# One gather chunk of 48 fetched row by row by the sync engine, in loops of 12 blocks

## The chip, the cores and the metric

The kernel runs on one core of one Trainium2 chip. Its metric is device time in microseconds, the median of several executions. A core has TensorE (PE, matrix products), VectorE (DVE), ScalarE (ACT), GpSimd (POOL), and the sync engine (SP), which here only waits and issues transfers. Sixteen DMA engines move the data that any of them asks for.

## What is computed

The reference is a small graph network over 6,250 nodes with 256 features and 206,250 edges sorted by destination. Two of its layers sum over edges:

```
agg = segment_sum(edge_weight[:, None] * x[src], dst)                     # layer 1
agg = segment_sum(messages(x[src], edge_attr_4, edge_attr_10), dst)       # layer 2
```

Both need, for every edge, the row of 256 floats (1 KB) of its source node, out of a table of nodes in HBM. Between the two lie a matrix product with two batch normalisations, a residual and a layer normalisation; behind them lies a last product.

## The kernel before

`build` runs six stages one after another: `prepare`, `sweep` for layer 1 (table `g_tab`), `second_product`, `between`, `sweep` for layer 2 (table `h2_tab`), `output`. The two calls of `sweep` are most of the time and are what the change touches.

A sweep goes over 403 blocks of 512 edges (`REAL_SB`), padded to 408 (`SB`). The 512 edges of a block lie as 4 chunks of 128, one edge to a partition. `m.rows` has 4 slots (`SLOTS`) of 4 chunks each. In a block:

- GpSimd (L574 to L583) waits until the block that used the slot before, four blocks back, has been summed, and issues 4 indirect DMAs (L581). Each gathers 128 rows of 1 KB, one to a partition, with the 128 indices in a column of `m.idx`. The completion adds 16 to `rows_landed[a]`.
- TensorE (L590 on) waits for the slot's 16 x 4 (L605), multiplies each chunk by a selection matrix (L611, one matmul call for each of the 4 chunks, which is two records of the trace) and raises `sums_ready`. In layer 1 it also computes the radial network (L598, L618) and the degrees (L625), and in both it transposes the sums (L632 or L637).
- ScalarE (L652 to L657) copies the sums out of PSUM; VectorE (L669 to L712) makes the next selection matrix and adds the transposed sums into a window of the accumulator in SBUF, at a column that it loads from SBUF into a register (L691, `value_load`).
- SP refills the indices (L557), and in layer 1 the edge embeddings (L554), a "half" of 4 blocks at a time. It waits for the half's last block (L553, L556), issues the transfer, and that is all it does in a sweep.

The loop on each engine is unrolled over `UNROLL` = 8 blocks (2 halves of 4 slots), 51 turns. One pass over the blocks (`rounds`) is enough for these inputs. Engines meet at semaphores only; each executes its own instructions in the order written. Only GpSimd uses the software queue q0; SP's transfers use the hardware queue q1.

Of the kernel before, what the change touches and what calls it, by code (L numbers as in the profile page):

```python
# [20 lines left out]
P = 128  # L21
J = 4
SB_EDGES = P * J
SLOTS = 4
HALVES = 2
UNROLL = HALVES * SLOTS
REAL_SB = -(-E // SB_EDGES)
STEPS = -(-REAL_SB // UNROLL)
SB = STEPS * UNROLL
W = 32  # L30
PAIRS = -(-N // (2 * P))
NPAD = PAIRS * 2 * P
# [28 lines left out]
class Memory:  # L61


    def __init__(self, nc, ctx):
        def sb(name, shape, dt=f32):
            return ctx.enter_context(nc.sbuf_tensor(name, shape, dt))
# [24 lines left out]
        more = part(2 * 2 * D).rearrange("p (b t f) -> p b t f", b=2, t=2)  # L91
        self.rows = sb("rows", [P, SLOTS, J, D])
        self.idx = sb("idx", [P, HALVES, SLOTS * J], i32)

        tiles = self.rows[:, :, :, :].rearrange("p a (c t) f -> p (a c) t f", c=2)
        self.tile_a, self.tile_b = tiles[:, 0:4], tiles[:, 4:8]
# [80 lines left out]
def at(i, *steps):  # L177

    return isinstance(i, int) and i in steps
# [317 lines left out]
            nc.gpsimd.memset(m.deg, 0.0)  # L497


def superblocks(nc, eng, m, body, peel_last=False):  # L500

    rounds = eng.value_load(m.rounds_i[0:1, 0:1], min_val=1, max_val=KROUND)
    with eng.Fori(0, rounds) as r:
        def step(i, u):
            gathers = len(range(u % SLOTS, REAL_SB, SLOTS))
            body(r * SB + i * UNROLL + u, i * UNROLL + u, u, r * STEPS + i, r * gathers + HALVES * i + u // SLOTS)
        with eng.Fori(0, STEPS - peel_last) as i:
            for u in range(UNROLL):  # L510
                step(i, u)
        if peel_last:
            for u in range(UNROLL):
                step(STEPS - 1, u)


def sweep(nc, m, layer, table, idx_rows, emb_rows):


    first = layer == 1  # L520
# [2 lines left out]
    with ctx:  # L523
        idx_landed = sems(nc, ctx, *(f"{tag}idx_landed{h}" for h in range(HALVES)))
        emb_landed = sems(nc, ctx, *(f"{tag}emb_landed{h}" for h in range(HALVES)))
        rows_landed = sems(nc, ctx, *(f"{tag}rows_landed{a}" for a in range(SLOTS)))
        (sel_ready, sums_ready, sums_sb, sumsT_ready, added, hid_ready, hid_sb, rad_ready, rad_sb, chain,
         mask_ready) = sems(nc, ctx, *(tag + n for n in (
             "sel_ready", "sums_ready", "sums_sb", "sumsT_ready", "added", "hid_ready", "hid_sb", "rad_ready",
# [8 lines left out]
        sums_out = [(m.agg_sb0 if first else m.agg_sb)[0:width, b, :] for b in range(2)]  # L538
        accs = m.agg3 if first else m.acc
        padding = range(REAL_SB, SB)  # L540

        @block.sync
        def _(sp):
            for h in range(HALVES):
                sp.sem_inc(idx_landed[h], 16)
                if first:
                    sp.sem_inc(emb_landed[h], 16)

            def refill(g, half, h):

                if first:
                    sp.wait_ge(hid_ready, g + 1)
                    sp.sem_inc(mark_s, 1)  # L553
                    sp.dma_start(m.emb[0:J * EMB, h, :], emb_rows[bass.ds(half, 1), :, :].rearrange("h k e -> k (h e)")).then_inc(emb_landed[h], 16)  # L554
                sp.wait_ge(sums_ready, g + 1 + SLOTS)
                sp.sem_inc(mark_s, 1)  # L556
                sp.dma_start(m.idx[:, h, :], idx_rows[bass.ds(half, 1), :, :].rearrange("h p s -> p (h s)")).then_inc(idx_landed[h], 16)  # L557
            rounds = sp.value_load(m.rounds_i[0:1, 0:1], min_val=1, max_val=KROUND)
            with sp.Fori(0, rounds) as r:
                with sp.Fori(0, STEPS) as i:  # L560
                    for h in range(HALVES):
                        refill(r * SB + i * UNROLL + SLOTS * h + SLOTS - 1, HALVES * i + HALVES + h, h)
            rounds = sp.value_load(m.rounds_i[0:1, 0:1], min_val=1, max_val=KROUND)
            for h in range(HALVES):
                for landed in (idx_landed, emb_landed)[:1 + first]:
                    sp.wait_ge(landed[h], rounds * (16 * STEPS) + 16)
                    sp.sem_inc(mark_s, 1)

        @block.gpsimd
        def _(pool):  # L570
            def step(g, t, u, n, f):
                if at(t, *padding):
                    return
                h, a = u // SLOTS, u % SLOTS  # L574
                if a == 0:
                    pool.wait_ge(idx_landed[h], 16 * n + 16)
                    pool.sem_inc(mark_p, 1)
                pool.wait_ge(sums_ready, g + 1)
                pool.sem_inc(mark_p, 1)
                for j in range(J):  # L580
                    pool.indirect_dma_start(out=m.rows[:, a, j, :], out_offset=None, in_=table,  # L581
                                            in_offset=bass.IndirectOffsetOnAxis(ap=m.idx[:, h, J * a + j:J * a + j + 1], axis=0)
                                            ).then_inc(rows_landed[a], 16)  # L583
            superblocks(nc, pool, m, step, peel_last=True)

        @block.tensor
        def _(pe):
            pe.sem_inc(sums_ready, SLOTS)

            def step(g, t, u, n, f):  # L590
                b, h, a = u % 2, u // SLOTS, u % SLOTS
                if first:
                    if a == 0:
                        pe.wait_ge(emb_landed[h], 16 * n + 16)
                    pe.wait_ge(hid_sb, g + SLOTS - 1)
                    pe.sem_inc(mark_pe, 1)
                    for q in range(2):
                        last = nc.tensor.matmul(hidden[b][:, P * q:P * (q + 1)], m.fc1[0:J * EMB, P * q:P * (q + 1)],  # L598
                                                m.emb[0:J * EMB, h, P * a:P * (a + 1)], start=True, stop=True)
                    last.then_inc(hid_ready, 1)  # L600
                if at(t, *padding):
                    pe.wait_ge(idx_landed[h], 16 * n + 16)
                    pe.sem_inc(mark_pe, 1)
                else:
                    pe.wait_ge(rows_landed[a], 16 * J * (f + 1))  # L605
                pe.wait_ge(sel_ready, g + 1)
                pe.wait_ge(sums_sb, g + SLOTS - 1)
                pe.sem_inc(mark_pe, 1)
                for j in range(J):
                    sel = m.sel0[:, b, j, :] if first else m.sel[:, b, j, :, :].rearrange("p c n -> p (c n)")  # L610
                    last = nc.tensor.matmul(sums[b], sel, m.rows[:, a, j, :], start=(j == 0), stop=(j == J - 1))  # L611
                last.then_inc(sums_ready, 1)
                if first:
                    pe.wait_ge(hid_sb, g + SLOTS + 1)
                    pe.wait_ge(rad_sb, g + 1)
                    pe.sem_inc(mark_pe, 1)
                    for q in range(2):
                        last = nc.tensor.matmul(radial[b][:, 2 * q:2 * q + 2], m.hid[:, b, q, :], m.fc2[:, :],  # L618
                                                start=True, stop=True)
                    last.then_inc(rad_ready, 1)  # L620
                pe.wait_ge(added, g + 1)
                pe.sem_inc(mark_pe, 1)
                if first:
                    for j in range(J):
                        nc.tensor.matmul(sumsT[b][:, 2 * W:3 * W], m.ones_b[:, :], m.maskb[:, b, j, :],  # L625
                                         start=(j == 0), stop=(j == J - 1))
                pe.wait_ge(sums_sb, g + SLOTS + 1)
                pe.sem_inc(mark_pe, 1)
                if first:

                    for k in range(2):
                        last = nc.tensor.transpose(sumsT[b][:, W * k:W * (k + 1)], sums_out[b][:, P * k:P * (k + 1)],  # L632
                                                   m.ident[0:W, 0:W])
                else:

                    for q, (_, (col, _)) in enumerate(PARTS[:4]):
                        last = nc.tensor.transpose(m.ps[2 + b][:, P * q:P * (q + 1)],  # L637
                                                   sums_out[b][:, MUL * col:MUL * (col + 2)], m.ident[:, :])
                last.then_inc(sumsT_ready, 1)
            superblocks(nc, pe, m, step, peel_last=True)  # L640

        @block.scalar
        def _(act):
# [1 line left out]
            if first:  # L645
                act.sem_inc(hid_sb, SLOTS)

            def step(g, t, u, n, f):
                b = u % 2
                if first:  # L650
                    act.wait_ge(hid_ready, g + 1)
# [383 lines left out]
                act.wait_ge(out_s[b], 16 * len(range(b, PAIRS, 4)))  # L1035


def build(nc, x, idx_rows, dst_rows, emb_rows, out, **w):
    ctx = ExitStack()
    with ctx:  # L1040
        m = Memory(nc, ctx)
        prepare(nc, m, w, x, idx_rows, dst_rows, emb_rows)
        sweep(nc, m, 1, m.g_tab, idx_rows, emb_rows)
        second_product(nc, m, w)
        between(nc, m)
        sweep(nc, m, 2, m.h2_tab, idx_rows, emb_rows)
        output(nc, m, out)


# [65 lines left out]
```

## Time and profile before

| | us |
|---|---|
| median of 3 runs (4409.34 to 4419.04) | 4411.48 |
| the profiled execution, its own time | 4414.49 |
| its span | 4412.7 |
| PE busy | 3342.2 (76%) |
| POOL busy | 3143.2 (71%) |
| DVE busy | 1179.3 (27%) |
| ACT busy | 716.1 (16%) |

The span is the time from the first to the last instruction in the trace. Busy time counts compute instructions and, for POOL, the generation of descriptors for an indirect DMA; waits, register operations and SP's issues of transfers are not in it. Matmuls overlap in the array and their ends are modelled, so that a high busy share of PE does not say that PE sets the pace.

### The profile page before, as it was taken

Reading aid. Unit: us, or ns where it says so; the run is one execution under the profiler, and the core shown is the slowest. Engines: PE = TensorE matmul, PEld = TensorE weight load, DVE = VectorE, ACT = ScalarE, POOL = GpSimd, SP = SyncE. Lnnn points to the kernel's source line nnn. Section 1 sums busy time; section 2 is a strip of 40 time slices with the busy share of each in tenths; the row PEclk is TensorE's granted clock in tenths of the full one; section 3 lists DMA queues with packets and bytes.
Section 4 is the critical chain, followed back from the end, with each engine's and each line's share of the span. In section 5 each row is a group of like instructions: output and inputs, shape, how many; then the busy total and the mean of one; then the engine's idle time right before and its main releaser. Section 6 shows DMA issues by size and latency. Waiting matters only on the chain. (4 is left out here: it accounts for less than half of the span.)

```text
span 4412.7 us, 60377 instructions
## 1 busy us (share of the span) xinstructions
PE 3342.2 (76%) x14986; PEld 2130.1 (48%) x14986; DVE 1179.3 (27%) x3804; ACT 716.1 (16%) x1969; POOL 3143.2 (71%) x3274
## 2 busy tenths in 40 slices
PE   6888888888888888888746666666666666666668
PEld 5454454544444444545424444444444444444447
DVE  6122122212122122212462222222222222222223
ACT  5111111111111111111250000000000000000000
POOL 3777777777777777777237777777777777777771
PEclk9778778778788777877868888888887878788789
DMA  7333333333333333333443333333333333333335
GB/s 242 108 109 110 109 110 109 109 109 109 109 109 109 110 109 110 109 110 109 130 138 104 105 104 105 104 105 104 105 104 105 104 104 105 103 105 105 104 104 146
DMA packets 246354, 496.01 MB, mean 112 GB/s; under 512 B 86095, under 2 KB 137185, under 8 KB 246201
## 3 DMA queue, kind: packets, MB, share of 16 engines
q0 software_dynamic: 154752, 422.78, 32.3%
q1 hardware_dynamic: 84942, 66.54, 5.1%
q10 hardware_dynamic: 6636, 6.40, 0.4%
q8 instruction: 11, 0.18, 0.0%
q14 instruction: 13, 0.11, 0.0%
HBM read 462.83 MB, written 32.67 MB: 112 GB/s over the span
## 5 line engine op out<-in xcount | busy, mean ns | idle before, releaser
L581 POOL DMA_INDIRECT rows<-h_tab,idx x1612 | 1543.8, 958 | 496.7 <-issue 434.6
L581 POOL DMA_INDIRECT rows<-g_tab,idx x1612 | 1529.5, 949 | 493.4 <-issue 422.4
L611 PE MATMUL bank<-rows,sel 128*128 128x256 f32 x3264 | 1105.1, 498 | 409.6 <-DMA rows<-h_tab,idx 402.7
L611 PE MATMUL bank<-rows,big 128*32 128x256 f32 x3264 | 1084.7, 493 | 261.4 <-DMA rows<-g_tab,idx 220.7
L611 PEld LDWEIGHTS bank<-rows,sel 128*128 128x128 f32 x3264 | 776.5, 249 | 628.6 <-issue 493.9
L611 PEld LDWEIGHTS bank<-rows,big 128*32 128x32 f32 x3264 | 409.5, 136 | 753.5 <-issue 605.2
L637 PE MATMUL bank<-ident,agg_sb 128*128 128x128 f32 x1632 | 277.9, 297 | 277.5 <-ACT agg_sb L657 277.5
L637 PEld LDWEIGHTS bank<-ident,agg_sb 128*128 128x128 f32 x1632 | 185.0, 149 | 475.0 <-issue 475.0
L699 DVE TENSOR_TENSOR coef<-big,bank 128x16 f32 x408 | 69.8, 171 | 1250.1 <-PE bank L618 1250.1
L656 ACT ACTIVATE agg_sb<-bank 128x64 f32<-128x64 f32 x408 | 91.0, 223 | 1856.1 <-PE bank L611 1856.1
L710 DVE TENSOR_TENSOR big<-big,bank 128x32 f32 x408 | 76.8, 188 | 1173.1 <-PE bank L637 1173.1
L618 PEld LDWEIGHTS bank<-fc,big 128*128 128x128 f32 x1632 | 243.2, 214 | 227.8 <-issue 227.8
L657 ACT ACTIVATE big<-bank 32x256 f32<-32x256 f32 x408 | 152.0, 372 | 1179.4 <-PE bank L611 1179.4
L598 PE MATMUL bank<-big 40*128 40x128 f32 x1632 | 315.5, 318 | 23.5 <-issue 23.2
L678 DVE TENSOR_TENSOR sel<-maskf,coef 128x512 f32<-128x512 f32 x409 | 283.4, 693 | 58.1 <-DVE maskf L669 0.2
L618 PE MATMUL bank<-fc,big 128*128 128x2 f32 x1632 | 278.2, 275 | 0.0
L598 PEld LDWEIGHTS bank<-big 40*128 40x128 f32 x1632 | 233.4, 204 | 43.5 <-issue 26.7
L712 DVE TENSOR_TENSOR big<-big,bank 128x96 f32 (+1 forms) x816 | 221.4, 271 | 54.9 <-PE bank L632 13.2
L652 ACT ACTIVATE big<-bank 128x256 f32<-128x256 f32 x408 | 156.3, 383 | 490.1 <-PE bank L598 490.1
L669 DVE TENSOR_TENSOR maskb<-iota,rel 128x128 bf16<-128x128 f32 x409 | 119.7, 293 | 264.9 <-issue 264.9
L669 DVE TENSOR_TENSOR maskf<-iota,rel 128x128 f32<-128x128 f32 x409 | 120.8, 295 | 252.8 <-issue 252.8
L657 ACT ACTIVATE agg_sb<-bank 128x256 f32<-128x256 f32 x408 | 154.3, 378 | 0.0
(99 smaller groups left out, 1419.2 us busy)
## 6 DMA issues: line engine op xcount, KB each, us to landing
rows<-g_tab,idx POOLq DMA_INDIRECT x1612
rows<-h_tab,idx POOLq DMA_INDIRECT x1612, 2.7
big<-in_emb_rows SPq DMA_DIRECT2D x102, 80.0 KB
xh_tab<-rows SPq DMA_DIRECT2D x25, 256.0 KB, 2.2
g_tab<-rows SPq DMA_DIRECT2D x25, 256.0 KB, 2.5
big<-xh_tab SPq DMA_DIRECT2D x5, 1280.0 KB, 13.9
x_tab<-rows SPq DMA_DIRECT2D x25, 256.0 KB, 2.1
h_tab<-rows SPq DMA_DIRECT2D x25, 256.0 KB, 2.2
```

The source lines that it names most:

```text
L581: pool.indirect_dma_start(out=m.rows[:, a, j, :], out_offset=None, in_=table, in_offset=bass.IndirectOffsetOnAxis(ap=m.idx[:, h, J * a + j ...
L598: last = nc.tensor.matmul(hidden[b][:, P * q:P * (q + 1)], m.fc1[0:J * EMB, P * q:P * (q + 1)], m.emb[0:J * EMB, h, P * a:P * (a + 1)], st ...
L611: last = nc.tensor.matmul(sums[b], sel, m.rows[:, a, j, :], start=(j == 0), stop=(j == J - 1))
L618: last = nc.tensor.matmul(radial[b][:, 2 * q:2 * q + 2], m.hid[:, b, q, :], m.fc2[:, :], start=True, stop=True)
L637: last = nc.tensor.transpose(m.ps[2 + b][:, P * q:P * (q + 1)], sums_out[b][:, MUL * col:MUL * (col + 2)], m.ident[:, :])
L652: nc.scalar.activation(m.hid[:, b, :, :], hidden[b].rearrange("p (q e) -> p q e", q=2), ACT.Silu, scale=EMB ** -0.5).then_inc(hid_sb, 1)
L656: nc.scalar.activation(sums_out[b][:, D:D + MUL], sums[b][:, MUL:2 * MUL], ACT.Copy)
L657: nc.scalar.activation(sums_out[b][:, 0:D], sums[b], ACT.Copy).then_inc(sums_sb, 1)
L669: nc.vector.tensor_tensor(mask, m.iota[:, :].unsqueeze(1).to_broadcast([P, J, W]), rel.unsqueeze(2).to_broadcast([P, J, W]), ALU.is_equal) ...
L678: nc.vector.tensor_tensor(m.sel[:, b], mask.unsqueeze(2).to_broadcast([P, J, 4, W]), c.unsqueeze(3).to_broadcast([P, J, 4, W]), ALU.mult). ...
L710: nc.vector.tensor_tensor(window, window, m.ps[2 + b][:, P:P + W], ALU.add)
L712: nc.vector.tensor_tensor(window, window, new, ALU.add).then_inc(added, 1)
```

## The change

`HALVES` goes from 2 to 3, so a turn has 12 blocks and there are 34 turns (408 blocks as before). In turns 0 to 32 the last chunk (j = 3) of the last block (u = 11) is no longer gathered by GpSimd: it issues 47 indirect DMAs in such a turn in place of 48. The last turn keeps all its gathers. SP brings the 128 rows of that chunk instead, into a new tile `fetched` of 128 x 256 floats, by 128 DMAs of one row each. Their addresses come from indices of nodes that SP loads into registers, 32 by one call, from a new input `single_rows` in HBM. Four semaphores (one for each 32 partitions) count the rows. TensorE waits for the four ahead of the fourth matmul of block 11, and uses `m.fetched` there.

In the order written, a turn of SP is: wait until block 11 of the turn before has been summed (it was the last to use `fetched`), fetch 64 rows, refill half 0, fetch 64 rows, refill halves 1 and 2. The counts of landed gathers are no longer the same in every slot, so `superblocks` works them out from `gathers_of`.

```diff
-HALVES = 2
+HALVES = 3
 UNROLL = HALVES * SLOTS
...
+FETCHED = {UNROLL - 1: 0}
+GROUP = 32
...
+        self.fetched = sb("fetched", [P, len(FETCHED), D])
...
+def gathers_of(t):
+
+    return 0 if t >= REAL_SB else J - (t % UNROLL in FETCHED and t < SB - UNROLL)
...
+        unfetched = range(SB - UNROLL, SB)
+
+        def fetch(eng, q, i, at0, n):
+
+            _, nodes = nc.values_load_multi_w_load_instructions(
+                single_rows[bass.ds(i * len(FETCHED) + q, 1), at0:at0 + n], engines=[eng.engine], min_val=0, max_val=N - 1,
+                skip_runtime_bounds_check_because="indices of nodes lie below the number of nodes by kind")
+            for p, node in enumerate(nodes):
+                eng.dma_start(m.fetched[at0 + p:at0 + p + 1, q, :], table[bass.ds(node, 1), :]).then_inc(
+                    fetch_landed[q][(at0 + p) // GROUP], 16)
...
+            def refills(r, i, halves):
+                for h in halves:
+                    refill(r * SB + i * UNROLL + SLOTS * h + SLOTS - 1, HALVES * i + HALVES + h, h)
+
             with sp.Fori(0, rounds) as r:
-                with sp.Fori(0, STEPS) as i:
-                    for h in range(HALVES):
-                        refill(r * SB + i * UNROLL + SLOTS * h + SLOTS - 1, HALVES * i + HALVES + h, h)
+                with sp.Fori(0, STEPS - 1) as i:
+                    sp.wait_ge(sums_ready, r * SB + i * UNROLL + SLOTS)
+                    sp.sem_inc(mark_s, 1)
+                    fetch(sp, 0, i, 0, GROUP)
+                    fetch(sp, 0, i, GROUP, GROUP)
+                    refills(r, i, range(0, 1))
+                    fetch(sp, 0, i, 2 * GROUP, GROUP)
+                    fetch(sp, 0, i, 3 * GROUP, GROUP)
+                    refills(r, i, range(1, HALVES))
+                refills(r, STEPS - 1, range(HALVES))
...
-                for j in range(J):
+                for j in range(J if at(t, *unfetched) or u not in FETCHED else J - 1):
                     pool.indirect_dma_start(out=m.rows[:, a, j, :], out_offset=None, in_=table,
...
-                    pe.wait_ge(rows_landed[a], 16 * J * (f + 1))
+                    pe.wait_ge(rows_landed[a], 16 * f)
...
                 for j in range(J):
+                    rows = m.rows[:, a, j, :]
+                    if j == J - 1 and u in FETCHED and not at(t, *unfetched):
+                        for landed in fetch_landed[FETCHED[u]]:
+                            pe.wait_ge(landed, 16 * GROUP * (s + 1))
+                            pe.sem_inc(mark_pe, 1)
+                        rows = m.fetched[:, FETCHED[u], :]
...
-                    last = nc.tensor.matmul(sums[b], sel, m.rows[:, a, j, :], start=(j == 0), stop=(j == J - 1))
+                    last = nc.tensor.matmul(sums[b], sel, rows, start=(j == 0), stop=(j == J - 1))
```

## Rows read from the trace of the kernel before

**Rows 1.** The page, busy time by engine, and the chain that ended last.

```profile
PE 3342.2 (76%) x14986; PEld 2130.1 (48%) x14986; DVE 1179.3 (27%) x3804; ACT 716.1 (16%) x1969; POOL 3143.2 (71%) x3274
...
PE 1%; DVE 0%; issue 0%; DVEq 0%
```

**Rows 2.** Groups by line: busy us, mean ns | idle before and what ended it.

```profile
L581 POOL DMA_INDIRECT rows<-h_tab,idx x1612 | 1543.8, 958 | 496.7 <-issue 434.6 <-PE bank L611 62.2
L581 POOL DMA_INDIRECT rows<-g_tab,idx x1612 | 1529.5, 949 | 493.4 <-issue 422.4 <-PE bank L611 70.7 <-DMA idx<-in_idx_rows 0.3
```

**Rows 3.** Timeline of POOL in sweep 2: start us, us, instruction, idle before it.

```profile
2314.54 0.94 POOL L581 DMA_INDIRECT rows<-h_tab,idx  x1 [0.30 <-issue]
2315.79 0.95 POOL L581 DMA_INDIRECT rows<-h_tab,idx  x1 [0.30 <-PE bank L611]
2317.04 0.95 POOL L581 DMA_INDIRECT rows<-h_tab,idx  x1 [0.30 <-issue]
```

**Rows 4.** Waits of all engines: us in total, times, longest.

```profile
PE bank L611 <- DMA rows<-h_tab,idx: 402.7, 310, 16.1
PE bank L611 <- DMA rows<-g_tab,idx: 220.7, 173, 5.9
POOL rows L581 <- PE bank L611: 132.8, 436, 0.3
```

**Rows 5.** Waits of SP's queue.

```profile
SPq L556 <- PE bank L611: 2245.6, 204, 26.0
SPq L553 <- PE bank L598: 1627.4, 102, 24.9
```

**Rows 6.** Line 554, SP's instructions for one refill of embeddings: ns min/median/max, starts.

```profile
L554 SPq FUSED_REGOPS  x102: 52/55/60, 133.9 to 2150.8; - x102
L554 SPq MOVE big<-in_emb_rows x102: 29/29/29, 134.0 to 2150.9; - x102
L554 SPq DMA_DIRECT2D big<-in_emb_rows x102: 312/312/384, 134.1 to 2150.9; - x102
```

**Rows 7.** Line 557, the same for one refill of indices.

```profile
L557 SPq FUSED_REGOPS  x204: 42/46/65, 135.8 to 4349.3; - x102
L557 SPq MOVE idx<-in_idx_rows x204: 29/29/29, 135.9 to 4349.4; - x102
L557 SPq DMA_DIRECT2D idx<-in_idx_rows x204: 332/342/382, 135.9 to 4349.5; - x102
```

**Rows 8.** Line 554 in the stretch 1034.2 to 1035, and its DMA in the timeline.

```profile
L554 SPq FUSED_REGOPS  x1: 52/52/52, 1034.4 to 1034.4; - x1
...
1034.55 0.31 SPq L554 DMA_DIRECT2D big<-in_emb_rows  x1
```

**Rows 9.** Timeline of SP at the kernel's start, issues with fixed addresses.

```profile
0.76 0.43 SPq L286 DMA_DIRECT2D rows<-in_x  x1
1.25 0.45 SPq L260 DMA_DIRECT2D big<-in_w1T  x1
1.75 0.42 SPq L261 DMA_DIRECT2D eps_w<-in_eps  x1
```

**Rows 10.** Line 691, the load of one register from SBUF, on VectorE's sequencer.

```profile
L691 DVEq TENSOR_LOAD <-base_i x816: 299/305/328, 110.2 to 4347.9; - x164
L691 DVEq FUSED_REGOPS  x816: 190/190/204, 110.5 to 4348.3; - x164
```

**Rows 11.** Line 560, SP's loop, and line 578, a register operation of POOL.

```profile
L560 SPq FUSED_REGOPS  x102: 128/133/162, 108.8 to 4320.1; - x102
L560 SPq ALU_OP  x102: 32/33/33, 157.1 to 4349.9; - x102
L560 SPq COMPARE_BRANCH  x102: 40/45/50, 157.2 to 4349.9; - x102
...
L578 POOLq ALU_OP  x704: 32/32/35, 111.0 to 4311.8; - x176
```

**Rows 12.** Line 557 in the stretch 3000 to 3100: issue to landing.

```profile
DMA to landing us min/median/max: 1.6/1.7/1.7
```

**Rows 13.** Line 611, the matmuls on gathered rows in sweep 2.

```profile
L611 PE MATMUL bank<-rows,sel x3264: 378/454/767, 2302.3 to 4348.9; 128*128 128x256 f32 x192
```

**Rows 14.** DMA queues: packets, MB, share of 16 engines' span.

```profile
q0 software_dynamic: 154752, 422.78, 32.3%
q1 hardware_dynamic: 84942, 66.54, 5.1%
```

More of the change, by code:

```diff
@@ L506, in step @@
         def step(i, u):
-            gathers = len(range(u % SLOTS, REAL_SB, SLOTS))
-            body(r * SB + i * UNROLL + u, i * UNROLL + u, u, r * STEPS + i, r * gathers + HALVES * i + u // SLOTS)
+            mates = range(u % SLOTS, UNROLL, SLOTS)
+            a_round = sum(gathers_of(t) for t in range(u % SLOTS, SB, SLOTS))
+            so_far = sum(gathers_of(v if not at(i, STEPS - 1) else SB - UNROLL + v) for v in mates if v <= u)
+            body(r * SB + i * UNROLL + u, i * UNROLL + u, u, r * STEPS + i,
+                 r * a_round + i * sum(gathers_of(v) for v in mates) + so_far, r * (STEPS - 1) + i)
         with eng.Fori(0, STEPS - peel_last) as i:
@@ L514, in superblocks, with sweep @@
                 step(STEPS - 1, u)
-def sweep(nc, m, layer, table, idx_rows, emb_rows):
+def sweep(nc, m, layer, table, idx_rows, emb_rows, single_rows):
     first = layer == 1
@@ L526, in sweep @@
         rows_landed = sems(nc, ctx, *(f"{tag}rows_landed{a}" for a in range(SLOTS)))
+        fetch_landed = [sems(nc, ctx, *(f"{tag}fetch_landed{q}_{k}" for k in range(P // GROUP))) for q in range(len(FETCHED))]
         (sel_ready, sums_ready, sums_sb, sumsT_ready, added, hid_ready, hid_sb, rad_ready, rad_sb, chain,
@@ L570, in _, with step @@
         def _(pool):
-            def step(g, t, u, n, f):
+            def step(g, t, u, n, f, s):
                 if at(t, *padding):
@@ L588, in _, with step @@
             pe.sem_inc(sums_ready, SLOTS)
-            def step(g, t, u, n, f):
+            def step(g, t, u, n, f, s):
                 b, h, a = u % 2, u // SLOTS, u % SLOTS
@@ L646, in _, with step @@
                 act.sem_inc(hid_sb, SLOTS)
-            def step(g, t, u, n, f):
+            def step(g, t, u, n, f, s):
                 b = u % 2
@@ L1035, in _, with build @@
                 act.wait_ge(out_s[b], 16 * len(range(b, PAIRS, 4)))
-def build(nc, x, idx_rows, dst_rows, emb_rows, out, **w):
+def build(nc, x, idx_rows, dst_rows, emb_rows, single_rows, out, **w):
     ctx = ExitStack()
@@ L1042, in build @@
         prepare(nc, m, w, x, idx_rows, dst_rows, emb_rows)
-        sweep(nc, m, 1, m.g_tab, idx_rows, emb_rows)
+        sweep(nc, m, 1, m.g_tab, idx_rows, emb_rows, single_rows)
         second_product(nc, m, w)
         between(nc, m)
-        sweep(nc, m, 2, m.h2_tab, idx_rows, emb_rows)
+        sweep(nc, m, 2, m.h2_tab, idx_rows, emb_rows, single_rows)
         output(nc, m, out)
@@ L1091 @@
         "idx_rows": halves_again(superblocked(src).reshape(-1, SLOTS, P, J).swapaxes(1, 2).reshape(-1, P, SLOTS * J)),
+        "single_rows": superblocked(src)[:, :, J - 1, 0].reshape(STEPS, UNROLL, P)[:, list(FETCHED)].reshape(-1, P),
         "dst_rows": dst4.reshape(SB, SB_EDGES),
```

## The prediction

> **What bounds the kernel now.** I read the busy shares first. PE has the largest, 76%, POOL 71% [rows 1]; the chain that ended last covers only the last stage (1% of the span, PE in `output`) and says nothing of the sweeps, so it is put aside. Next the groups by line: in each sweep POOL issues 1,612 indirect DMAs. Busy time plus the idle time before them is 1543.8 + 496.7 = 2040.5 us in sweep 2 and 1529.5 + 493.4 = 2022.9 us in sweep 1 [rows 2], together 4063.4 of 4412.7 us. The idle part is not slack: the timeline shows 0.95 us of work and 0.30 us before the next, without end, and the 0.30 is the same whether "issue" or a matmul ended it [rows 3]. The waits agree: POOL's 436 waits on PE never last over 0.3 us, while PE stands 402.7 + 220.7 us before rows that have not landed [rows 4]. So a sweep runs at POOL's pace of 1.255 us a gather in sweep 1 and 1.266 in sweep 2 (the sums above over 1,612), in spite of PE's higher share. Twelve blocks, 48 gathers, take 60.2 and 60.8 us, 60.5 on average. SP is nearly free: it waits 2245.6 + 1627.4 us [rows 5].
>
> **What it removes.** One gather in 48, in 33 turns of two sweeps: 33 x (1.255 + 1.266) = 83.2 us off POOL. If nothing else came late, a turn would last 47 gathers, 59.0 or 59.5 us, 59.3 on average, and the time would be 4414.5 - 83 = 4331 us. I work from the profiled execution's own 4414.49 us, 3 us above the median of the runs.
>
> **What it adds: SP's turn.** 128 DMAs and the loads of 128 indices come onto SP in each of 66 turns. The rows are wanted by the fourth matmul of block 11; the fetch of the next turn may not begin before that matmul is done, since there is one `fetched` tile. So from one end of block 11 to the next SP's work is in series with itself: start, 64 rows, refill, 64 rows, landing, matmul. POOL's 59.3 us is the cover; what SP's circle lasts beyond it is paid whole. POOL can run at most four blocks ahead and then stands, because block 15's slot is that of block 11.
>
> The price of one fetched row. The nearest rows are SP's own refills, also with a start address out of registers. Such an issue is a FUSED_REGOPS (46 to 55 ns), a MOVE (29) and the DMA instruction (312 for the embeddings, 342 for the indices) [rows 6, 7]. They don't overlap: the register work begins at 1034.4 and the DMA at 1034.55 [rows 8], 0.15 us for 0.081 us of instructions, so some 0.03 us lies between one and the next; DMAs with fixed addresses follow each other at 0.49 and 0.50 us, of which 0.43 to 0.45 is the instruction [rows 9]. No row has a DMA of one partition. It has fewer descriptors, but 312 ns for 40 partitions and 342 for 128 say that most of the price does not go with the size. I take 0.312 + 0.046 + 0.029 + 3 x 0.03 = 0.48 us, 128 x 0.48 = 61.4 us.
> Bounds: below, one plain register operation (32 ns [rows 11]) in place of two and two gaps: 0.312 + 0.032 + 0.06 = 0.404, or 51.7 us. Above, 0.342 + 0.060 + 0.029 and three gaps of 0.05 as with fixed addresses: 0.58, or 74.4 us.
>
> The price of the loads. Four loads of 32 registers from HBM; the trace has only loads of a single register from SBUF, 305 ns each [rows 10]. Lower bound: a load costs that whatever its length, 4 x (0.305 + 0.03) = 1.3 us. Upper: each of the 128 values costs a full load, 128 x 0.335 = 43 us. I take 1.3 us, since the call names 32 values and the nearest row is of one load instruction; whether the reads inside it overlap no row can tell, and this is my weakest step, so the other answer is a rival with a large chance.
>
> The rest of the circle: half 0's refill in its middle, 0.48 us in sweep 2 and twice that in sweep 1, 0.7; ahead of the next fetch the index refill of half 2, which also waits for block 11, and the loop's own instructions (0.033 + 0.045 + 0.133 [rows 11]), together 0.7; landing of the last row 1.7 us [rows 12]; the two records of the fourth matmul, 2 x 0.454 = 0.9 [rows 13]. Refill 1 and the embeddings of refill 2 lie beside the landing. Sum: 61.4 + 1.3 + 0.7 + 0.7 + 1.7 + 0.9 = 66.7 us.
>
> That is 7.4 us over POOL's 59.3 and 6.2 over the 60.5 of now. 66 x 6.2 = 409 us. In the last turn of each sweep POOL begins three blocks ahead and nothing fetches: some 10 us back each, 20. **Forecast: 4414.5 + 409 - 20, about 4805 us**, slower. Its own range goes from 0.44 us a row (circle 61.6, 4465 us) to the upper bound of the row's price (circle 79.7, 66 x 19.2 = 1267 us, 5660).
>
> **What costs nothing.** Twelve blocks in a turn in place of eight: the same 408 blocks, fewer branches, on engines that wait for POOL (as long as it bounds). The four more waits on PE come once in 12 blocks, and PE now stands 220.7 / 403 = 0.55 us a block before rows in sweep 1, 1.0 in sweep 2 [rows 4]; if SP bounds, it waits there anyway. The index refill of half 0 comes after 64 rows, some 33 us into the turn, and POOL wants it at 59. The DMA engines: q1's packets took 5.1% of 16 engines' time for 84,942, 42 ns each, q0's 32.3% [rows 14]. Were every row cut into 16 packets, 8,448 rows would take 135,168 x 42 ns = 5.7 ms of 70.6 ms, 8%, on engines that are 32.3 + 5.1 = 37% busy. A slower gather could cost something: bounded by 0, and by the difference between the sweeps' 1.255 and 1.266 us for 3,158 gathers, 35 us. I take none.
>
> **The rivals.**
> 1. *SP keeps up: faster.* For it: every term of mine above the floor is an allowance, and with 0.404 us a row the circle is 51.7 + 1.3 + 4.0 = 57.0 us, under POOL's 59.3. It decides from 0.42 us a row (54 us of issues), and 0.43 is even with now. A one-row DMA that issues in 0.25 us would be enough. Against it: no SP issue with a register address in the trace is that short. Time: 4331, with up to 35 us of slower gathers 4366.
> 2. *The reads inside a load go one after another.* For it: of the 305 ns of a load of one, a plain register operation explains 33, so 0.27 is the trip; nothing shows trips overlapping. 128 x 0.27 = 34.8 us in place of 1.3: circle 100.2, 66 x 39.7 = 2620 us more, 7015 us. With shorter trips less, down to the forecast. Against it: the row is one load's whole handling, and part of 0.27 may be paid once.
> Beside this stands a rule: the Trainium skill, Runtime: NRT & Kernel Launch, Instruction fetch mechanics, states about 200 ns for each register even in bulk, as each load is a round trip to HBM. By it the loads would be an estimated 25.6 us a turn and the time an estimated 6400 us. No row of this trace has a load of more than one register.
> 3. *No effect:* the circle is by chance within 0.2 us of 60.8, which with the 20 us of the last turns gives 4414.
>
> **Numbers.** Chances: forecast 0.36, rival 1 0.33, rival 2 0.28, rival 3 0.03. The forecast's lower bound of the row's price gives 0.01 of it to faster: faster by over 0.2% 0.34 (9 us, about what a measurement of this kernel tells from no change), within it 0.03, slower 0.63. The range for 8 times in 10 has to take in both signs: from 4320 (rival 1) to 6700, which leaves out about the upper half of rival 2.
>
> **What would show it.** SP's issues of `fetched`: if they start 0.48 us apart, the price is right; above 0.42 SP decides. Its TENSOR_LOADs: 0.3 us, or 6 to 9 us each. PE's wait ahead of the fourth matmul of block 11: about 7 us a turn in the forecast, 41 in rival 2, none in rival 1. POOL's waits on PE: now 0.3 us at the longest, then one of several us in each turn; in rival 1 still 0.3. A gather that stays at 0.95 us shows the DMA term right. I am wrong outright if POOL still runs without a gap.

## The result and the profile after

The changed kernel takes 5722.49 us (median of 4 runs, 5720.41 to 5730.64) beside 4413.15 us for the kernel before. The ratio is 1.297, with a 95% interval of 1.295 to 1.299: 1309 us slower. The forecast was slower by 391 us. The direction held, but the size was missed by a factor of 3.3: the cover that the work had was right, and the price of the work under it was not. 5722 lies outside the forecast's own range, 4465 to 5660, in which only the row's price varied and the loads stayed at 1.3 us. It lies in the wide one, 4320 to 6700, because rival 2 stretched it upwards.

The groups of the page after that answer to [rows 2], with the matmuls that read the fetched tile (busy us, mean ns | idle before, and what ended it):

```profile
L614 POOL DMA_INDIRECT rows<-h_tab,idx x1579 | 1520.2, 963 | 1167.5 <-PE bank L650 713.4
L614 POOL DMA_INDIRECT rows<-g_tab,idx x1579 | 1501.3, 951 | 1181.8 <-PE bank L650 738.4
...
L650 PE MATMUL bank<-fetched,sel 128*128 128x256 f32 x66 | 39.4, 700 | 988.9 <-DMA fetched<-h_tab 988.9
...
L650 PE MATMUL bank<-fetched,big 128*32 128x256 f32 x66 | 34.0, 619 | 914.5 <-DMA fetched<-g_tab 914.5
```

A gather still costs 951 and 963 ns (949 and 958 before), and there are 66 fewer. But GpSimd, which never waited for a matmul beyond its usual 0.30 us, now stands 1451.8 us before them. PE stands 1903.4 us before the fetched rows, in 66 waits, 28.8 us each, while its waits on gathered rows shrink from 623 to 292 us. TensorE's mean granted clock is lower over the span, 0.738 beside 0.807, but its busy time is not longer (3145.8 us beside 3342.2), and what its matmuls wait for is rows: the clock is not what lengthens the turn. The waits of all engines, as in [rows 4]:

```profile
POOL rows L614 <- PE bank L650: 1451.7, 263, 22.1
PE bank L650 <- DMA fetched<-h_tab: 988.9, 33, 31.6
PE bank L650 <- DMA fetched<-g_tab: 914.5, 33, 30.6
```

And SP's own, which were 2245.6 and 1627.4 us [rows 5], are almost gone. SP is now the engine that doesn't wait:

```profile
SPq L578 <- PE bank L650: 104.9, 72, 15.2
SPq L575 <- PE bank L631: 35.8, 3, 13.5
```

One turn in SP's timeline (start us, us; a group of DMAs with the time between them is one line):

```profile
1003.57 31.90 SPq L561 DMA_DIRECT2D fetched<-g_tab  x64
1035.75 0.29 SPq L576 DMA_DIRECT2D big<-in_emb_rows  x1
1036.40 0.36 SPq L579 DMA_DIRECT2D idx<-in_idx_rows  x1
1042.00 31.46 SPq L561 DMA_DIRECT2D fetched<-g_tab  x64
1073.73 0.29 SPq L576 DMA_DIRECT2D big<-in_emb_rows  x1
1074.37 0.36 SPq L579 DMA_DIRECT2D idx<-in_idx_rows  x1
1075.00 0.29 SPq L576 DMA_DIRECT2D big<-in_emb_rows  x1
1075.86 0.36 SPq L579 DMA_DIRECT2D idx<-in_idx_rows  x1
1084.38 32.30 SPq L561 DMA_DIRECT2D fetched<-g_tab  x64
```

From first row to first row are 80.8 us, where twelve blocks took 60.5 before. 66 turns x 20.3 us are 1340; the last turn of each sweep, which fetches nothing, gives some of it back (the prediction put that at 20 us), which leaves about the 1309. Each group of 64 hides a load in its middle, and two empty stretches show the others: 1036.76 to 1042.00 and 1076.22 to 1084.38. By line, SP's instructions of the fetch (ns min/median/max, first and last start):

```profile
L557 SPq TENSOR_LOAD <-in_single_rows_ptr x264: 1000/1145/1735, 110.9 to 5596.2; - x132
L557 SPq FUSED_REGOPS  x264: 37/37/48, 112.0 to 5597.4; - x132
L557 SPq ALU_OP  x264: 38/42/63, 112.0 to 5597.5; - x132
L557 SPq TENSOR_LOAD <-in_single_rows x264: 3337/3622/4152, 112.1 to 5597.5; - x132
...
L561 SPq FUSED_REGOPS  x8448: 37/37/48, 115.7 to 5614.0; - x197
L561 SPq MOVE fetched<-g_tab x4224: 29/29/38, 115.8 to 2767.8; - x192
L561 SPq DMA_DIRECT2D fetched<-g_tab x4224: 224/225/324, 115.8 to 2767.9; - x192
```

A row is 37 + 29 + 225 ns and the time between, cheaper than I took it. A load is two instructions, not one: first 1.145 us for the pointer to the table, then 3.62 us for the 32 registers. With the operations between they are 5.0 us, four times a turn.

### The profile page after: what moved, and what is told of

Its sections match the earlier page's. It is cut to its first block and busy times, and to the rows that moved or that the text cites. A ratio compares the mean times of both kernels' runs of the same rounds, so it can differ in the third digit from the quotient of the medians.

```text
span 5721.9 us, 86547 instructions
## 1 busy us (share of the span) xinstructions
PE 3145.8 (55%) x14986; PEld 2058.7 (36%) x14986; DVE 1182.7 (21%) x3804; ACT 694.5 (12%) x1952; POOL 3091.3 (54%) x3208
## 5 line engine op out<-in xcount | busy, mean ns | idle before, releaser
L614 POOL DMA_INDIRECT rows<-h_tab,idx x1579 | 1520.2, 963 | 1167.5 <-PE bank L650 713.4
L614 POOL DMA_INDIRECT rows<-g_tab,idx x1579 | 1501.3, 951 | 1181.8 <-PE bank L650 738.4
L650 PE MATMUL bank<-rows,sel 128*128 128x256 f32 x3198 | 946.7, 448 | 211.9 <-DMA rows<-h_tab,idx 210.4
L650 PE MATMUL bank<-rows,big 128*32 128x256 f32 x3198 | 969.9, 457 | 81.6 <-DMA rows<-g_tab,idx 81.4
L650 PEld LDWEIGHTS bank<-rows,sel 128*128 128x128 f32 x3198 | 683.5, 225 | 363.5 <-issue 261.0
L650 PE MATMUL bank<-fetched,sel 128*128 128x256 f32 x66 | 39.4, 700 | 988.9 <-DMA fetched<-h_tab 988.9
L650 PEld LDWEIGHTS bank<-rows,big 128*32 128x32 f32 x3198 | 373.7, 127 | 505.2 <-issue 304.7
L650 PE MATMUL bank<-fetched,big 128*32 128x256 f32 x66 | 34.0, 619 | 914.5 <-DMA fetched<-g_tab 914.5
L650 PEld LDWEIGHTS bank<-fetched,sel 128*128 128x128 f32 x66 | 16.6, 312 | 1001.2 <-issue 1001.2
L631 PE MATMUL bank<-big 40*128 40x128 f32 x1632 | 336.5, 334 | 4.8 <-issue 4.5
```

The source lines that it names most:

```text
L650: last = nc.tensor.matmul(sums[b], sel, rows, start=(j == 0), stop=(j == J - 1))
```

## The experiments

Each kernel is the changed one with the edit shown, except where it says otherwise.

**One load a turn.** The registers of the first 32 serve all four groups.

```diff
-                    fetch(sp, 0, i, 0, GROUP)
+                    nodes = load(sp, 0, i, 0, GROUP)
+                    fetch(sp, 0, i, 0, GROUP, nodes)
...
-                    fetch(sp, 0, i, 3 * GROUP, GROUP)
+                    fetch(sp, 0, i, 3 * GROUP, GROUP, nodes)
```

> Indices are loaded once a turn (32 registers) and used for all four groups of 32 rows, so that 96 rows of the fetched chunk are not the right ones; all 128 transfers stay. Theory A, SP's instructions in series set the turn (128 rows x 0.42 us, four loads of 5.0 us, about 2.8 us before the loop's first instruction, 4 us of refill, landing and matmul): three loads fewer take 15 us off each of 66 turns, 5722 - 990 = 4730 us. Theory B, the loads are hidden and what takes the time is the traffic of 128 small transfers, in landing or in slower gathers: no change, 5722. Theory C, loads are short but each waits for the transfers before it to drain: then the one load left takes about 20 us and the time stays near 5700.

4329.02 us, ratio 0.980 (0.978 to 0.983): 1393 us less than with four loads. B and C fall. A named the right cause but missed by 400 us, since the edit took away more than three loads. Line 565 of this kernel:

```profile
L565 SPq DMA_DIRECT2D fetched<-g_tab x4224: 224/228/328, 115.8 to 2055.8; - x192
...
L565 SPq FUSED_REGOPS  x2112: 37/37/43, 115.7 to 4171.9; - x192
```

2,112 register operations for 8,448 rows: an address is worked out once for a register and reused by the other three groups. Without the operation a row costs (20.94 - 0.23) / 63 = 0.33 us, with it 0.414 (below), so 96 rows a turn lose 8.2 us. Then the circle is 80.8 - 15 - 8.2 = 57.6 us, under the 59.3 of GpSimd, and it is hidden: PE waits 4.3 us for fetched rows in the whole kernel. The edit was not the clean one that I took it for.

**Fixed addresses**, no loads:

```diff
-            for p, node in enumerate(nodes):
-                eng.dma_start(m.fetched[at0 + p:at0 + p + 1, q, :], table[bass.ds(node, 1), :]).then_inc(
+            for p, node in enumerate(range(at0, at0 + n)):
+                eng.dma_start(m.fetched[at0 + p:at0 + p + 1, q, :], table[node:node + 1, :]).then_inc(
```

> All 128 transfers of one row, but from fixed addresses: no loads and no register work, so the fetched rows are not the right ones. Theory A: 128 x 0.27 = 35 us on SP, far under GpSimd's 59.3 us a turn, and the loop is short enough that no instructions are fetched anew: GpSimd sets the pace, 4413 - 83 = 4330 us. Theory B, the traffic of small transfers costs by itself: well above 4330, up to 5700.

4327.26 us, ratio 0.980 (0.977 to 0.983), as by theory A. The 128 rows brought here are the same in every turn, so this run alone says little of scattered ones; the last run below, with the real rows, does.

**No fetch**, and no wait for it:

```diff
-                    fetch(sp, 0, i, 0, GROUP)
-                    fetch(sp, 0, i, GROUP, GROUP)
-                    refills(r, i, range(0, 1))
-                    fetch(sp, 0, i, 2 * GROUP, GROUP)
-                    fetch(sp, 0, i, 3 * GROUP, GROUP)
-                    refills(r, i, range(1, HALVES))
+                    refills(r, i, range(HALVES))
...
-                        for landed in fetch_landed[FETCHED[u]]:
-                            pe.wait_ge(landed, 16 * GROUP * (s + 1))
```

> Turns of 12 blocks, 47 gathers in a turn, no fetch at all and no wait for it; the matmul reads a tile of zeros in place of the chunk. Theory A: the gain alone, 4413 - 83 = 4330 us, and the same as with 128 transfers from fixed addresses to within 10 us. Theory B: 4330 here, but much less than with the transfers.

4332.04 us, ratio 0.981 (0.978 to 0.984). So 66 gathers fewer are worth 83 us, as worked out from [rows 2], and 8,448 transfers of one row cost nothing measurable as traffic: with and without them the time is the same to within 5 us. Theory B is gone; what costs is SP's own time, for its loads and issues.

**Turns of 12 blocks alone**, in the kernel before:

```diff
-HALVES = 2
+HALVES = 3
```

> The kernel before with turns of 12 blocks and nothing else changed: all 48 gathers, no fetch. Theory A (SP's instructions in series set the turn): GpSimd bounds as before, 4413 us. Rival: longer loops cost by themselves, as instructions of PE, DVE or GpSimd are fetched anew in each turn: 34 turns x 2 x 2.8 us = 190 us more, 4600.

4410.95 us, ratio 0.9993 (0.9983 to 1.0004). The longer turn costs nothing.

**Indices from SBUF.** One transfer a turn ahead brings them.

```diff
-                single_rows[bass.ds(i * len(FETCHED) + q, 1), at0:at0 + n], engines=[eng.engine], min_val=0, max_val=N - 1,
+                m.single[0:1, at0:at0 + n], engines=[eng.engine], min_val=0, max_val=N - 1,
...
                     fetch(sp, 0, i, 3 * GROUP, GROUP)
+                    singles(bass.ds(i + 1, 1))
```

> The 128 indices of a turn are brought into SBUF by one transfer a turn ahead and loaded into registers from there, 32 by an instruction; everything is computed. Theory A: the load of a pointer (1.1 us) ahead of each load goes; if the 3.6 us of the load itself are round trips to HBM that get shorter in SBUF (0.11 us a register to perhaps 0.06), a call costs 2 to 3 us and the turn is 8 to 12 us shorter: 4930 to 5190 us. If the 3.6 us stay, 5722 - 66 x 4.6 + 66 x 0.4 = 5445. Theory B or C: 5700.

4978.77 us, ratio 1.128 (1.124 to 1.131), in the stated range. Its load is one instruction:

```profile
L559 SPq TENSOR_LOAD <-single x264: 2028/2103/2180, 112.2 to 4855.6; - x132
```

The pointer's 1.145 us is gone and the load is 1.5 us shorter, 2.7 us and the small operations a call, four times. First rows at 1018.64 and 1088.26 give a turn of 69.6 us, 11.2 less, and 66 x 11.2 = 739 us less than 5722 is 4983.

**Sixteen indices to a load.**

```diff
-                    fetch(sp, 0, i, 0, GROUP)
-                    fetch(sp, 0, i, GROUP, GROUP)
+                    for k in range(4):
+                        fetch(sp, 0, i, 16 * k, 16)
```

> As the changed kernel, but the indices are loaded 16 by an instruction, eight loads a turn in place of four; everything is computed. Theory A with a price by register (0.3 us + 0.104 us for each, from 3.6 us for 32) and 1.15 us for the pointer of each: 8 x 3.3 = 26.4 us of loads in place of 19.9, 66 x 6.5 = 430 us more, 6150. If a load costs the same whatever its length: 66 x 20 = 1320 us more, 7040. If only the number of registers counts and the pointer is hidden: 5722.

6195.99 us, ratio 1.404 (1.401 to 1.407), 46 us over the 6150 of theory A. The price goes by the register, with a fixed part for the pointer:

```profile
L557 SPq TENSOR_LOAD <-in_single_rows_ptr x528: 1012/1121/1572, 110.3 to 6081.5; - x176
...
L557 SPq TENSOR_LOAD <-in_single_rows x528: 1713/1844/2313, 111.8 to 6082.8; - x176
```

1.844 us for 16 and 3.622 for 32 are 0.111 us a register and 0.07 fixed.

**96 rows of 128.**

```diff
-                    fetch(sp, 0, i, 3 * GROUP, GROUP)
...
-                        for landed in fetch_landed[FETCHED[u]]:
+                        for landed in fetch_landed[FETCHED[u]][:3]:
```

> SP fetches 96 of the 128 rows (three groups, three loads); the last 32 rows of the chunk are left out of the sum. Theory A: 32 x 0.42 + 5.0 = 18.4 us off the turn, 80.8 - 18.4 = 62.4, still over GpSimd's 59.3: 5722 - 66 x 18.4 = 4508 us. If the loop's shorter code also saves the instructions that are fetched anew, 2.8 us less a turn: 4330. A rival in which SP's work beside the loads is hidden: 5722 - 66 x 5 = 5390.

4445.85 us, ratio 1.007 (1.005 to 1.009). SP in sweep 1 and in sweep 2:

```profile
1059.89 31.92 SPq L562 DMA_DIRECT2D fetched<-g_tab  x64
...
1098.31 13.08 SPq L562 DMA_DIRECT2D fetched<-g_tab  x32
...
1122.59 7.62 SPq L562 DMA_DIRECT2D fetched<-g_tab  x18
...
3033.31 31.57 SPq L562 DMA_DIRECT2D fetched<-h_tab  x64
...
3092.20 31.36 SPq L562 DMA_DIRECT2D fetched<-h_tab  x64
```

A turn is 62.7 us in sweep 1, as worked out (62.4), and 58.9 in sweep 2 (59.5 on average), where GpSimd's 59.5 cover it. I had taken one number for both, and the time fell 62 us below the 4508 of theory A. SP has no embeddings to refill in sweep 2, some 0.6 us in its circle for half 0. The larger part stands at its loop's branch (line 587), first in sweep 1, then in sweep 2:

```profile
L587 SPq COMPARE_BRANCH  x1: 50/50/50, 1052.1 to 1052.1; - x1
L587 SPq FUSED_REGOPS  x1: 137/137/137, 1054.6 to 1054.6; - x1
...
L587 SPq COMPARE_BRANCH  x1: 45/45/45, 3086.6 to 3086.6; - x1
L587 SPq FUSED_REGOPS  x1: 128/128/128, 3086.9 to 3086.9; - x1
```

Between the two lie 2.4 us in sweep 1 and 0.2 in sweep 2. So the expectation's other case, a shorter loop that saves this time, held for one sweep of the two. 33 x (62.7 - 59.0) = 122 us over 4330 is 4452. PE's waits on fetched rows agree: 300.2 us in sweep 1 and 8.7 in sweep 2. The 32 rows without a load between them, 13.08 us, give the row's price: (13.08 - 0.23) / 31 = 0.414 us.

**Turns of 16 blocks**, indices from SBUF, one fetched chunk in 64. The longer turn is to give SP its cover.

```diff
-HALVES = 3
-UNROLL = HALVES * SLOTS
+HALVES = 2
+UNROLL = 16
...
+FULL = REAL_SB // UNROLL
...
                     fetch(sp, 0, i, 2 * GROUP, GROUP)
+                    refills(r, i, range(1, 2))
                     fetch(sp, 0, i, 3 * GROUP, GROUP)
-                    refills(r, i, range(1, HALVES))
...
+                    singles(bass.ds(i + 1, 1))
+                    refills(r, i, range(2, UNROLL // SLOTS))
```

> Indices loaded from SBUF as in the run before, and turns of 16 blocks with one fetched chunk in 64 (25 turns of 16 blocks, then 8 blocks; two halves of indices, refilled twice a turn); everything is computed. Theory A: SP needs some 70 us a turn, GpSimd 63 x 1.26 = 79 us, so the fetch is covered and one gather in 64 is saved: 2 x 25 x 1.26 = 63 us, 4413 - 63 = 4350, faster than the kernel before. Rival: a refill comes late behind the rows and GpSimd waits for indices: above 4400.

4514.5 us, ratio 1.022 (1.019 to 1.025): the rival. The rows were covered; a refill queued behind them on SP was not. GpSimd's waits:

```profile
POOL rows L626 <- DMA idx<-in_idx_rows: 175.5, 75, 6.9
```

**The same with the first refill earlier:**

```diff
-                    fetch(sp, 0, i, GROUP, GROUP)
                     refills(r, i, range(0, 1))
+                    fetch(sp, 0, i, GROUP, GROUP)
```

> As the run with turns of 16 blocks, with one difference: the refill of indices that GpSimd waited 3.3 to 3.7 us for in each turn is issued after 32 fetched rows, not after 64. Theory A: SP's 70 us lie under GpSimd's 79 again and no refill is late: 4413 - 63 = 4350 us, faster than the kernel before. Rival: another refill, or the rows themselves, come late in its place: 4400 to 4515.

4379.88 us beside 4424.85 for the kernel before on that chip, ratio 0.9895 (0.9878 to 0.9912): 45 us faster, between the two expectations. Most of the wait went; a second refill was the next one late:

```profile
POOL rows L626 <- DMA idx<-in_idx_rows: 39.4, 29, 5.0
```

**And with the second refill in the middle of the third group of rows:**

```diff
-                    fetch(sp, 0, i, 2 * GROUP, GROUP)
-                    refills(r, i, range(1, 2))
+                    fetch(sp, 0, i, 2 * GROUP, GROUP, lambda: refills(r, i, range(1, 2)))
```

> As the run before (turns of 16 blocks, indices from SBUF, everything computed), with the refill of indices for the second group of blocks issued after 80 rows in place of 96, some 7 us earlier, for which GpSimd still waited 39 us in 29 turns. Theory A: nothing is late any more and the whole of the 50 gathers is gained, 63 us, a ratio to the kernel before of 0.986. Rival: those waits were not what was missing, and the ratio stays at 0.9895, 46 us.

4352.83 us beside 4414.84, ratio 0.9856 (0.9839 to 0.9872), everything computed: 62 us faster than the kernel before, where 50 gathers at 1.26 us are 63. No wait on indices lasts over the usual 0.3 us any more:

```profile
POOL rows L627 <- PE bank L663: 89.0, 292, 0.3
...
POOL rows L627 <- DMA idx<-in_idx_rows: 8.2, 27, 0.3
```

## Why the prediction was right in sign and wrong in size

**What bounds, and the gain:** right. GpSimd sets the pace, and 33 x 2 gathers fewer are 83 us when nothing else is late (4327 to 4332 in three kernels, 4331 predicted).

**SP's circle in series:** right as a form. SP hardly waits (141 us against 3873), PE waits for the fetched rows and GpSimd behind it. The working of the terms, for a turn in sweep 1:

| term | predicted us | measured us |
|---|---|---|
| 128 rows | 61.4 (0.48 each) | 53.0 (0.414 each) |
| loads of indices | 1.3 | 20 (4 x 5.0) |
| loop end to loop start | in the 0.7 below | 2.45 more |
| refill of half 0 | 0.7 | 1.2 |
| refill and loop | 0.7 | 0.7 |
| last row to its matmul | 1.7 | 1.1 |
| fourth matmul | 0.9 | 1.0 |
| sum | 66.7 | 79.4 of 80.8 |

Of the remaining 1.4 us about 1 goes to three pauses of 0.36 us between SP's instructions, of which the last section tells.

**The step that failed is the price of the loads**, the term that I called the weakest: 1.3 us a turn by one flat 305 ns for a load instruction, measured 20. 18.7 us x 66 are 1234 us, and they outweigh the 918 us by which the whole forecast was short. It failed in two ways. That a load is paid by the register, and not once, is shown by 16 against 32 to a load; with the upper bound of 43 us, the other end of my own interval, the term would have been 23 us too high where it was 18.7 too low. And a table in HBM takes a load of its pointer ahead of each call, 1.145 us, for which the sum had no term. Two smaller errors worked against each other: the row's price was 8.4 us too high a turn, since a DMA of one row issues in 225 ns (312 was the smallest in [rows 6]), and the loop's start was 2.45 us too low.

**Rival 2** had the mechanism, reads one after another, but its 0.27 us a read was 2.4 times too large, as the 305 ns of a load of one seem to be mostly paid once: from SBUF 2.10 us for 32 against 0.305 for one [rows 10] give an estimated 0.058 us a register, the first on SP and the second on VectorE's queue. Its 7015 us were 1293 us too high, further off than the forecast's 918 too low. Beside the measured 0.111 us from HBM, the 200 ns for each register of the Trainium skill (Runtime: NRT & Kernel Launch, Instruction fetch mechanics) are too high by a factor of 1.8; the estimate of 6400 us that followed from it missed by 700 us, with the row's price and the pointer's load wrong beside it. The measurement decides: 0.111.

**Rival 1** decided at 0.42 us a row with cheap loads, and the row's 0.414 meets that. It would still not have come true: with 1.3 us of loads and everything else as measured the circle is 80.8 - 18.7 = 62.1 us, over GpSimd's 59.3 and over the 60.5 of before. The kernel with indices from SBUF says the same: 69.6 us a turn, of which 8.6 are loads, leave 61.0 without any. So the loads are nearly the whole of the loss, but cheap loads alone would not have made it a gain in a turn of 12 blocks.

**Costed at nothing:** 12 blocks in a turn (shown), the traffic (shown), the gathers' own time (951 and 963 ns, shown). PE's four more waits cost nothing either: with them the fixed addresses took 4327 us, without them the kernel without a fetch 4332. The index refill of half 0 was not late here; in a turn of 16 blocks with two halves the same kind of refill was, and cost 176 us until it was moved.

The signs to look for: rows 0.48 us apart, measured 0.414, still by itself under the 0.42 from which SP was to decide; loads at 0.3 or 6 to 9 us, measured 3.6 after 1.1; PE's wait at the fourth matmul about 7 or 41 us a turn, measured 28.8.

## What to carry to other kernels

Price each instruction that a call expands to, and give a call that fills n registers n times a read, not one instruction's time: here 0.11 us each from HBM with 1.1 for the pointer, 0.06 from SBUF. Work moved to an idle queue has a cover only as long as a turn, in series with its own buffer; when it doesn't fit, lengthen the turn rather than give up, and then look at what stands behind it in that queue, since small refills that nobody used to wait for are the next thing late. And an edit that takes away a load may take away address work too; look at the counts of instructions before the verdict.

## What was not expected of the hardware

In some loops SP loses time at the branch. In the changed kernel, line 586 (the loop), between 1073 and 1084 us:

```profile
L586 SPq COMPARE_BRANCH  x1: 50/50/50, 1076.3 to 1076.3; - x1
L586 SPq FUSED_REGOPS  x1: 133/133/133, 1078.8 to 1078.8; - x1
```

2.45 us lie between them. With fixed addresses, where a row is one instruction in place of three, the same two are 0.3 us apart:

```profile
L583 SPq COMPARE_BRANCH  x1: 45/45/45, 1060.1 to 1060.1; - x1
L583 SPq FUSED_REGOPS  x1: 128/128/128, 1060.4 to 1060.4; - x1
```

The queue that brings instructions moved 375 packets in the changed kernel, 180 with one load or with 96 rows, and 18 with fixed addresses; before it was 13:

```profile
q14 instruction: 375, 3.06, 0.2%
```

The 180 fit with the branches: with one load, as with 96 rows, the 2.4 us stand at the branches of sweep 1 alone. There a turn of SP has 331 instructions in the trace (96 rows) or 323 (one load), and in sweep 2, without the 12 for the embeddings, 319 and 311. Where the branch costs its 2.4 us, SP also pauses for 0.36 us three or four times in a turn of the changed kernel, 128 instructions apart, in place of the usual 0.04; where it doesn't, these pauses are missing too.

This agrees with the Trainium skill (Runtime: NRT & Kernel Launch, Instruction fetch mechanics), by which a taken branch to a target outside the window of instructions held has to fetch it first. That it is fetching is inferred from these counts and gaps. The sweeps of one kernel differ in the length of the loop and in its place in the program, and no run tells these two apart. SP's one-row DMAs issue in 225 ns from a register address and in a median of 252 from a fixed one, and rows with fixed addresses follow each other at (18.97 - 0.25) / 63 = 0.30 us.
